# Transposing attention probabilities with DMA transfers instead of TensorE, in a four-layer block on eight cores

### Which function is being tuned?

```python
# 1: attention, 32 heads of 16, 8 key/value heads (4 queries each), rope, causal in 256 rows
qkv = x @ w_qkv.T + b_qkv
probs = softmax(where(mask, rope(q) @ rope(k).T * hd**-0.5, min))
out = (probs @ v) @ w_dense.T + b_dense
# 2: base matrix, plus the best 2 of 28 LoRA experts of rank 8
out = x @ base_W.T + sum over e of gate[e] * 2 * (x @ lora_A[e].T) @ lora_B[e].T
# 3: polynomial branch of 6 orders and a gated feed-forward of width 1248
up = x @ up_w.T;  delta = x @ gate_w.T - local_point
out = up @ local.T + sum over m of (sign^m * |delta|^m / m! * up * keep) @ fuse[m].T
out = out + (silu(x @ g.T) * (x @ u.T)) @ d.T
# 4: gated feed-forward of width 512, with biases
x1, x2 = split(x @ w12.T + b12);  out = (silu(x1) * x2) @ w3.T + b3
```

### Which lines change?

The exponentials now stay in their score bank: `exp` reads and writes it. `phi` and `plo` split the untransposed bank into one fp16 tile of 128 x 1024 (high half, low half), and SyncE then issues one DMA transpose of that tile per unit, from SBUF to SBUF, from the queue that also loads the weights. `pv` waits for the transfer. Both sides of it have three buffers. The two banks that took the transposes are score banks now, so there are four (two while tile 1's last units run, since tile 0's feed-forward needs the others). The first weight pair is loaded in two transfers, `x` of tile 1 goes first, ScalarE runs one small activation early, and the lists of all engines are in a new order. Some waits of a step changed places.

```diff
+SCORE_BANKS = (0, 1, 2, 3) * 5 + (2, 3) * 2
 SP_ORDER = """
-x.0 x.1 w.0.0 w.1.0 w.2.0 w.3.0 w.4.0 w.5.0 w.6.0 w.7.0 w.8.0 w.10.0 w.11.0 w.9.0 w.12.0 w.15.0 w.14.0 lp.0 w.13.0
+x.1 x.0 w.0.1 w.0.2 w.1.0 w.2.0 w.3.0 w.4.0 w.5.0 w.6.0 w.7.0 probt.0 probt.1 lp.0 w.8.0 probt.2 probt.3 probt.4
+w.10.0 probt.5 probt.6 probt.7 w.12.0 probt.8 probt.9 probt.10 w.11.0 w.9.0 probt.11 probt.12 w.14.0 probt.13 w.16.0
...
-        pf = sb(top, "probs", [P, PF, H], F32)
-        ph = sb(top, "probs_hi", [P, PH, H], FP16)
-        pl = sb(top, "probs_lo", [P, PH, H], FP16)
+        pr = sb(top, "probs_hi_lo", [P, PS, 2, H], FP16)
+        prT = sb(top, "probsT_hi_lo", [P, PT, 2 * KT, P], FP16)
...
             def load(i, n):
+                if i == 0:
+                    c = columns(0, n)
+                    sp.dma_start(raw[:, 0, c], w_in[0, :, c]).then_inc(s_half if n == 2 else loaded(0)[0], 16)
+                    return
...
+            def probt(u):
+                sp.wait_ge(plo_done, u + 1)
+                if u >= PT:
+                    sp.wait_ge(pv_done, u - PT + 1)
+                sp.dma_start_transpose(prT[:, u % PT, :, :], pr[:, u % PS, :, :].rearrange("p x k -> p (x k)")).then_inc(
+                    transposed(u)[0], 16)
...
             def exps(u):
...
-                    act.activation(pf[:, u % PF, :], Sb[u % 2][:, :], ACT.Exp).then_inc(exp_done, 1)
+                    act.activation(Sb[u][:, :], Sb[u][:, :], ACT.Exp).then_inc(exp_done, 1)
...
             def phi(u):
-                act.wait_ge(probt_done, u + 1)
-                if u >= PH:
-                    act.wait_ge(pv_done, u - PH + 1)
-                act.activation(ph[:, u % PH, :], PTb[u % 2][:, :], ACT.Copy).then_inc(phi_done, 1)
+                act.wait_ge(exp_done, u + 1)
+                if u >= PS:
+                    act.wait_ge(*transposed(u - PS))
+                act.activation(pr[:, u % PS, 0, :], Sb[u][:, :], ACT.Copy).then_inc(phi_done, 1)
...
             def plo(u):
                 dve.wait_ge(phi_done, u + 1)
-                dve.tensor_tensor(pl[:, u % PH, :], PTb[u % 2][:, :], ph[:, u % PH, :],
+                dve.tensor_tensor(pr[:, u % PS, 1, :], Sb[u][:, :], pr[:, u % PS, 0, :],
                                   ALU.subtract).then_inc(plo_done, 1)
...
             def scores(u):
...
-                if u >= 2:
-                    pe.wait_ge(exp_done, u - 1)
-                v = Sb[u % 2][:, :].rearrange("p (j k) -> p j k", j=2 * nj)
+                if (before := last_in_bank(SCORE_BANKS[u], u)) is not None:
+                    pe.wait_ge(plo_done, before + 1)
+                v = Sb[u][:, :].rearrange("p (j k) -> p j k", j=2 * nj)
...
-            def probt(u):
-                pe.wait_ge(exp_done, u + 1)
...
-                transposes(pe, PTb[u % 2], [pf[:, u % PF, b * P:(b + 1) * P] for b in range(4)]).then_inc(probt_done, 1)
...
             def pv(u):
                 t, p, j0, nj = unit(u)
+                pe.wait_ge(*transposed(u))
...
-                            for x, half in enumerate((ph, pl)):
-                                ins = pe.matmul(v[:, ab, j0 + j, :], half[:, u % PH, b * P:(b + 1) * P],
+                            for x in range(2):
+                                ins = pe.matmul(v[:, ab, j0 + j, :], prT[:, u % PT, KT * x + b, :],
```

More of the change, by code:

```diff
@@ L46 @@
 HALVED = (0, 1, 2)
-PF, PH = 3, 3
+PS, PT = 3, 3
 BFIRST, BREST, BDENSE, BOUT = range(4)
@@ L59, with last_in_bank @@
 SHIFTED = tuple(range(NKV))
+SCORE_BANKS = (0, 1, 2, 3) * 5 + (2, 3) * 2
+def last_in_bank(b, below=UNITS):
+    own = [u for u in range(below) if SCORE_BANKS[u] == b]
+    return own[-1] if own else None
 QHEADS = (slice(0, 8), slice(8, 24), slice(24, 32))
@@ L79 @@
+probt.14 probt.15 w.13.0 probt.16 probt.17 w.15.0 probt.18 probt.19 w.17.0 probt.20 probt.21 w.20.0 probt.22 probt.23
+w.19.0 w.18.0 w.21.0 w.22.0 w.23.0 w.24.0 w.28.0 w.26.0 w.27.0 w.25.0 w.29.0 w.31.0 w.30.0 w.32.0 w.34.0 late.0 w.33.0
+out.0.0 out.1.0
 """
 ACT_ORDER = """
-brow.0 bias.0 const.0 centre.0.0 norm.0 centre.1.0 whi.0.1 xhi.0.0 norm.1 whi.1.1 xhi.1.0 whi.1.2 whi.2.2 whi.2.1
-qhi.0.0 khi.0 whi.3.0 kkeep.0 qkeep.0.0 qhi.0.1 qhi.1.0 whi.4.0 evac.0 khi.1 exp.0 qkeep.0.1 qhi.0.2 exp.1 phi.0
@@ L84 @@
[L84 to L92, removed]
+brow.0 centre.1.0 bias.0 norm.1 centre.0.0 table.0 norm.0 whi.0.1 xhi.1.0 xhi.0.0 whi.1.1 const.0 whi.1.2 whi.2.1
@@ new lines @@
+whi.2.2 qhi.0.0 khi.0 whi.3.0 kkeep.0 qkeep.0.0 qhi.0.1 whi.4.0 evac.0 qkeep.0.1 qhi.1.0 exp.0 phi.0 qhi.0.2 exp.1
+phi.1 qkeep.0.2 exp.2 phi.2 khi.1 qkeep.0.3 exp.3 qhi.1.1 phi.3 exp.4 phi.4 kkeep.1 exp.5 qkeep.1.0 phi.5 exp.6 phi.6
+exp.7 phi.7 exp.8 qkeep.1.1 exp.9 exp.10 phi.8 whi.10.0 phi.9 evac.1 phi.10 exp.11 chi.0 whi.12.0 qhi.1.2 qkeep.1.2
+phi.11 exp.12 phi.12 qkeep.1.3 exp.13 off.0.0 phi.13 exp.14 square.0.1 xhi.0.1 phi.14 exp.15 phi.15 exp.16 exp.17
+whi.11.0 phi.16 rexp.0 exp.18 phi.17 whi.16.0 hhi.0.0 phi.18 whi.14.0 whi.13.0 exp.19 phi.19 off.0.1 exp.20 phi.20
@@ new lines @@
+exp.21 phi.21 xhi.0.2 whi.15.0 exp.22 exp.23 phi.22 orders.0 phi.23 whi.17.0 hhi.0.1 chi.1 silu.0.0 whi.18.0 off.1.0
+whi.19.0 square.1.1 xhi.1.1 hhi.0.2 whi.20.0 rexp.1 whi.21.0 hhi.1.0 whi.22.0 off.1.1 xhi.1.2 silu.0.1 whi.24.0
+whi.23.0 hhi.1.1 hhi.1.2 silu.1.0 hhi.0.3 whi.26.0 whi.27.0 whi.25.0 hhi.1.3 silu.1.1 whi.28.0 whi.29.0 hhi.0.4
+whi.30.0 silu.1.2 silu.0.2 whi.31.0 hhi.0.5 hhi.1.4 whi.32.0 hhi.1.5 xhi.0.3 whi.34.0 whi.33.0 mean.1 xhi.1.3 silu.0.3
+hhi.0.6 mean.0 silu.1.3 hhi.1.6 lastoff.0 out.0.1 lastoff.1 out.1.1
@@ L93 @@
 """
 DVE_ORDER = """
[L96 to L105, removed]
+fill.8 stats.1 stats.0 wlo.0.1 xlo.0.0 xlo.1.0 rope.0.0 klo.0 qlo.0.0 rope.0.1 rope.1.0 qlo.0.1 max.0 max.1 rope.0.2
@@ new lines @@
+max.2 max.3 qlo.0.2 plo.0 plo.1 rope.1.1 max.4 qlo.1.0 plo.2 max.5 klo.1 qlo.1.1 plo.3 plo.4 max.6 max.7 ctx.0.0 plo.5
+max.8 plo.6 max.9 plo.7 max.10 ctx.0.1 max.11 ctx.0.2 plo.8 ctx.0.3 plo.9 plo.10 rope.1.2 clo.0 max.12 max.13 qlo.1.2
+plo.11 bstat.0.0 plo.12 max.14 back.0.0 max.15 plo.13 max.16 fvar.0.1 xlo.0.1 plo.14 max.17 plo.15 route.0.0 max.18
+ctx.1.0 route.0.1 plo.16 plo.17 hlo.0.0 max.19 plo.18 bstat.0.1 max.20 plo.19 back.0.1 max.21 plo.20 fstat.0.2 plo.21
+max.22 max.23 xlo.0.2 ctx.1.1 plo.22 plo.23 powers.0.0 ctx.1.2 ctx.1.3 hlo.0.1 clo.1 powers.0.1 bstat.1.0 back.1.0
@@ L106 @@
+fvar.1.1 xlo.1.1 hmul.0.0 hlo.0.2 route.1.0 route.1.1 hlo.1.0 bstat.1.1 back.1.1 fstat.1.2 xlo.1.2 powers.1.0
+powers.1.1 hlo.1.1 hmul.1.0 hlo.1.2 hlo.1.3 hlo.0.3 hmul.1.1 hmul.0.1 hlo.0.4 hmul.0.2 hlo.0.5 hlo.1.4 bstat.0.2
+hmul.1.2 off.0.2 back.0.2 hlo.1.5 fstat.0.3 xlo.0.3 bstat.1.2 off.1.2 back.1.2 fstat.1.3 ubias.0 gbias.0 xlo.1.3
+hmul.0.3 gbias.1 hlo.0.6 ubias.1 hmul.1.3 bstat.0.3 hlo.1.6 off.0.3 back.0.3 bstat.1.3 off.1.3 back.1.3
 """
 POOL_ORDER = """
-fill.3 fill.0 ident.0 fill.4 fill.2 tri.0 fill.5 fill.1 rsf.0.0 bias.0 rsf.1.0 whi.0.2 wlo.0.2 wlo.1.1 wlo.1.2 wlo.2.1
@@ L110 @@
[L110 to L114, removed]
@@ L115 @@
-wlo.28.1 wlo.28.2 wlo.30.1 wlo.31.1 wlo.30.2 wlo.29.2 wlo.29.1 wlo.32.2 wlo.32.1 rsb.0.2 wlo.34.1 wlo.31.2 wlo.34.2
-rsb.1.2 rsf.0.3 wlo.33.1 rsf.1.3 wlo.33.2 rsb.0.3 rsb.1.3
+fill.3 fill.0 ident.0 fill.4 fill.2 tri.0 fill.5 rsf.1.0 fill.1 rsf.0.0 fill.7 whi.0.2 bias.0 wlo.0.2 wlo.1.1 wlo.1.2
+wlo.2.1 wlo.2.2 wlo.3.2 fill.6 orders.0 wlo.3.1 wlo.4.1 wlo.4.2 whi.6.0 vparts.0 wlo.6.1 whi.7.0 wlo.6.2 whi.5.0
+whi.8.0 wlo.8.2 wlo.8.1 wlo.7.2 wlo.5.1 wlo.7.1 wlo.10.1 wlo.5.2 vparts.1 wlo.12.2 wlo.10.2 rsb.0.0 wlo.12.1 whi.9.0
@@ new lines @@
+wlo.9.2 wlo.9.1 rsf.0.1 wlo.11.1 wlo.11.2 wlo.16.2 rsb.0.1 wlo.13.1 wlo.14.2 wlo.16.1 wlo.14.1 wlo.15.2 wlo.15.1
+rsf.0.2 wlo.17.2 wlo.17.1 wlo.18.2 rsb.1.0 wlo.18.1 rsf.1.1 wlo.19.1 wlo.20.1 wlo.19.2 wlo.20.2 wlo.21.1 wlo.21.2
+wlo.22.2 rsb.1.1 wlo.22.1 rsf.1.2 wlo.24.2 wlo.24.1 wlo.23.1 wlo.23.2 wlo.26.1 wlo.27.2 wlo.25.2 wlo.25.1 wlo.26.2
+wlo.27.1 wlo.28.1 wlo.29.2 wlo.28.2 wlo.30.1 wlo.30.2 wlo.29.1 wlo.31.1 rsb.0.2 wlo.32.1 wlo.31.2 wlo.32.2 rsb.1.2
+rsf.0.3 wlo.34.1 rsf.1.3 wlo.34.2 wlo.33.2 wlo.33.1 rsb.0.3 rsb.1.3
@@ L117 @@
 """
 PE_ORDER = """
[L120 to L138, removed]
+warm.0 warm.1 warm.2 warm.3 warm.4 warm.5 warm.6 warm.7 warm.8 warm.9 warm.10 warm.11 warm.12 warm.13 lntr.1.0 warm.14
@@ new lines @@
+warm.15 warm.16 lntr.0.0 warm.17 warm.18 warm.19 heads.1.0 heads.0.0 heads.0.1 heads.0.2 heads.1.1 heads.1.2 heads.0.3
+heads.0.4 heads.0.5 ktr.0 qtr.0.0 heads.0.6 heads.0.7 heads.0.8 scores.0 scores.1 qtr.0.1 heads.1.3 shift.0 scores.2
+scores.3 shift.1 qtr.0.2 shift.2 heads.1.4 heads.1.5 qtr.0.3 scores.4 scores.5 shift.3 shift.4 pv.0 pv.1 ktr.1 shift.5
+scores.6 scores.7 qtr.1.0 shift.6 qtr.1.1 pv.2 scores.8 shift.7 heads.1.6 heads.1.7 scores.9 pv.3 pv.4 scores.10
+scores.11 heads.1.8 pv.5 pv.6 pv.7 qtr.1.2 ctxtr.0 scores.12 scores.13 dense.0.0 dense.0.1 dense.0.2 dense.0.3 qtr.1.3
@@ new lines @@
+scores.14 scores.15 pv.8 pv.9 lntr.0.1 scores.16 pv.10 scores.17 pv.11 pv.12 moeh.0.0 moeh.0.1 moeh.0.2 scores.18
```

(55 more changed lines are left out.)

43 lines of the change are left out of this document (16 added, 27 removed).

### Where does the old version spend its time?

The page is one execution under the profiler, slowest core; times in us unless marked ns, Lnnn a source line. Parts: engine busy times, 40 slices in busy tenths (PEclk is TensorE's granted clock), DMA queues, the critical chain, the costliest instruction groups (busy, mean ns, idle before and its releaser), DMA issues.

```text
span 160.0 us, 3100 instructions; the slowest of 8 cores (159.0 to 160.0 us)
## 1 busy us (share of the span) xinstructions
PE 149.9 (94%) x1032; PEld 127.4 (80%) x1032; DVE 102.9 (64%) x250; ACT 99.1 (62%) x178; POOL 109.9 (69%) x117
## 2 busy tenths in 40 slices
...
GB/s 139 157 294 214 147 231 20 215 53 156 221 23 131 211 128 94 154 346 77 118 163 115 61 202 134 0 262 4 0 216 264 156 155 0 0 0 0 0 38 98
DMA packets 6222, 19.99 MB, mean 125 GB/s; under 512 B 696, under 2 KB 1336, under 8 KB 6208
## 3 DMA queue, kind: packets, MB, share of 16 engines
...
q10 hardware_dynamic: 304, 0.28, 0.6%
...
## 4 chain that ended last, share of the span: by engine, by line
PE 80%; DMA 6%; DVE 4%; ACT 3%; issue 3%; SPq 1%; POOLq 0%; POOL 0%; DVEq 0%; ACTq 0%
PE bank L960 28%; PE bank L1098 17%; PE bank L333 12%; PE bank L946 11%; DMA weights_raw<-w 6%; PE bank L1060 3%; PE bank L1020 3%; PE bank L1017 3%; PE bank L339 1%; PE bank L1162 1%; PE bank L1029 1%; DVE minus_max L735 1%; ACT probs L578 1%; SPq L384 1%; ACT kT_block_diagonal L556 1%
## 5 line engine op out<-in xcount | busy, mean ns | idle before, releaser
L446 POOL TENSOR_TENSOR weights_hi_lo<-weights_raw,weights_hi_lo 128x512 fp32r<-128x512 f32 x68 | 86.5, 1295 | 25.3 <-ACT weights_hi_lo L484 25.0
L960 PE MATMUL bank<-weights_hi_lo,xT_hi_lo 128*128 128x512 f32 x192 | 49.8, 400 | 0.0
L960 PEld LDWEIGHTS bank<-weights_hi_lo,xT_hi_lo 128*128 128x128 f32 x192 | 34.7, 188 | 7.7 <-issue 0.4
L484 ACT ACTIVATE weights_hi_lo<-weights_raw 128x1024 fp32r<-128x1024 f32 (+1 forms) x32 | 30.7, 982 | 13.4 <-DMA weights_raw<-w 6.4
L1098 PE MATMUL bank<-weights_hi_lo,hT_hi_lo 128*128 128x512 f32 (+1 forms) x114 | 30.2, 400 | 0.0
L946 PE MATMUL bank<-weights_hi_lo,xT_hi_lo 128*128 128x256 f32 x168 | 26.0, 289 | 1.3 <-ACT xT_hi_lo L522 1.3
L946 PEld LDWEIGHTS bank<-weights_hi_lo,xT_hi_lo 128*128 128x128 f32 x168 | 22.8, 188 | 2.9 <-ACT xT_hi_lo L522 1.9
L1098 PEld LDWEIGHTS bank<-weights_hi_lo,hT_hi_lo 128*128 128x128 f32 (+1 forms) x114 | 20.5, 188 | 4.2 <-ACT hT_hi_lo L610 0.2
L853 DVE TENSOR_TENSOR hT_hi_lo<-bank,hT_hi_lo 128x512 fp32r<-128x512 f32 (+3 forms) x14 | 8.2, 592 | 19.0 <-ACT hT_hi_lo L610 18.5
L735 DVE TENSOR_REDUCE minus_max<-bank 128x2 fp32r<-128x512 f32 (+1 forms) x24 | 16.1, 683 | 0.4 <-PE bank L1020 0.2
L740 DVE TENSOR_TENSOR probs_lo<-bank,probs_hi 128x512 f16<-128x512 f32 x24 | 16.2, 683 | 0.1
...
## 6 DMA issues: line engine op xcount, KB each, us to landing
...
```

The lines of the kernel that those rows point to most:

```text
L446: pool.tensor_tensor(lo, full, hi, ALU.subtract).then_inc(w_lo["pool"], 1)
L484: act.activation(hi, full, ACT.Copy).then_inc(w_hi["act"], 1)
L960: ins = pe.matmul(bank, xT[t][:, a, k * P:(k + 1) * P], weight(name, k, b), start=s == 0 and k == 0 and b == 0, stop=final and s == 3 and ...
```

### What were the times without the change?

| what | value |
|---|---|
| time, median of 3 runs | 161.86 us (161.65 to 165.9) |
| the profiled execution's own time | 161.75 us, span 160.0 us |
| TensorE busy | 149.9 us (94%) |
| GpSimd busy | 109.9 us (69%) |
| VectorE busy | 102.9 us (64%) |
| ScalarE busy | 99.1 us (62%) |
| bytes moved | 19.99 MB, 125 GB/s |
| 512 KB of weights, issue to landing (median) | 4.4 us |
| 256 KB of `x`, issue to landing | 4.5 us |
| 128 KB of output, issue to landing | 1.8 us |

### What was expected?

TensorE, busy 94% of the span, was taken to bound the kernel, with every engine full in the attention stage. Some 2.5 us there and 1 to 1.5 us in the opening, together about 3.5 off 161.9, gave 158.3 us (152.5 to 166.0).

### Did it help?

Change in run time: +11.5%.

The changed kernel takes 187.02 us (median of 10 runs, 180.09 to 193.08) where the kernel before takes 161.66 us in the same sessions. The slowest of these also had two cores at a granted clock of 0.78 and 0.79. The ratio is 1.1154, 95% interval 1.111 to 1.1199, from the two executions in which no core was held up in its opening (180.1 and 180.7 us). In most executions one to three of the eight cores lose another 5 to 8 us near the start, which is why the plain median lies above what the ratio says; the last two experiments explain this part. The forecast was 158.3 us.

The account below looks back on a forecast made before the run.

Parts of the forecast that it names:

- TensorE's 10.6 us: Attention stage: four transposes per unit, 0.44 us on the chain, 24 times, leave TensorE; filling all would give near 151 us.
- One reading: Attention stage: each of the 24 score units costs ScalarE two exponentials of 0.49 us and a 0.61 us high part.
- Slack and two more score banks: Attention stage: ScalarE's and VectorE's slack allows some 2.5 us; four score banks remove short waits for a bank.
- Half a weight pair first: Opening: half the first weight pair, asked for first, may land 1 to 1.5 us sooner.
- The 9.59 us load: Opening: the first weights were said to land 9.59 us after their issue, with everything starting behind them.
- A trip of 4.5 us with three places: Attention stage: three buffers, a 4.5 us DMA round trip and 1.3 us of splitting allow a unit every 1.9 us.
- today's pace: Attention stage: a unit every 1.9 us, 24 units in about 46 us, taken as the pace before the change.
- the rival: Attention stage: 6 to 7 us trips, 2.5 us or more per unit, stage 12 us longer; slower by over 2%: 0.28.
- the slow case: Attention stage 12 us longer with 6 to 7 us trips; TensorE lacks filler for about half, kernel takes 168 us.

Follow-up runs that it names:

- the last two experiments: GpSimd waits once for VectorE's first low-part subtraction: added to the changed kernel, 180.27 us; added to the changed kernel without its transfers, 165.28 us.

### Why was the prediction wrong?

It said 158.3 us, 2% faster, and gave 28% to a slowdown of over 2%. The kernel became 11.5% slower in the executions in which no core was held up in its opening, and its plain median went from 161.7 to 187.0 us. Of these 25 us, the transfers make 15, a hold-up in the opening of some cores 7, and the rest of the change (new orders, four banks, transposes gone from TensorE) 4, where a gain was forecast.

**The main cause is the DMA transposes themselves.** With all 24 transfers left out (and six places for the probabilities in place of three) the kernel takes 165.3 us, with them 180.3 us: 15 us. Both kernels have a wait that removes the hold-up described below. The transfers stretch the attention stage. On one core the last value matmul starts at 68.9 us before and 83.9 us after, and what follows takes 90 us in both; so each microsecond lost in the stage is lost at the end. Carrying the bytes is the smaller part. With plain copies of the same 256 KB on the same queue behind the same waits, the transfers cost 2.7 us in the times of the slowest core, and turning them into transposes added 12.4 us; on the cores that were not held up it was 4.7 and 9.9 us. A transposed 256 KB takes 1.93 us of the 16 DMA engines (136 GB/s), a plain one 0.74 us, if the weight loads beside them take the same in each kernel, and SyncE needs 1.26 us or more to issue it in place of 0.47 us. With weights in the same queue the DMA share of each 10 us stands at 0.77 to 1.24 from 30 to 90 us on one core (0.39 to 0.48 before, from 30 to 60 us). How the cost of the transposing divides between the rate of the DMA engines and SyncE's slow issue was not separated: with half the bytes about half of the transfers' loss (7 us) came back, but that kernel was still slower than the plain copies of twice the size, by 5.4 us (2.6 us on the cores not held up). Five places in place of three, tried on the half-size transfers, gave 2.4 us.

The page "Advanced Engine Details and Errata" of the Trainium skill, section "X-Bar Transpose (TRN2)", says that transposing DMAs on this chip run as fast as ordinary ones. These runs disagree: 1.93 us against 0.74 us for the same bytes between the same two tiles.

Step by step:

- *All engines are full in the attention stage, so most of TensorE's 10.6 us can't be used.* The runs bear this out, and none of it could be used. Without transposes of either kind the kernel takes 165.3 us, 4 us more than before. TensorE is busy 7.39 of 10 us from 30 to 40 us there, VectorE 9.81 and ScalarE 9.87. The last value matmul comes at 72 us, where it came at 69 us before the change, and the tail keeps its 90 us. One reading was too high for 8 of the 24 units: tile 0's take one exponential of 0.60 us, not two of 0.49 us.
- *Slack and two more score banks give 2.5 us.* This step failed: the part of the change without its transfers gives nothing back and costs 4 us. Whether that is the new orders, the tie of a score bank to the low part of its old unit, or the granted clock (0.84 in one of the stretches of 10 us, 1.00 in all of them before) was not isolated.
- *Half a weight pair first makes the opening 1 to 1.5 us shorter.* It failed. The 9.59 us load read from the chain was issued at 2.86 us and landed at 12.45 us, and was not the first pair's: ScalarE worked on its first weights from 9.0 to 9.4 us on. The half pair brings this to 8.2 to 8.9 us, but GpSimd's bias step then stands ahead of the work that TensorE needs, and the first value matmul starts at 26.3 us (26.1 us before, same core).
- *A trip of 4.5 us with three places just holds today's pace; only 6 to 7 us would break it.* This is the step that failed and turned the sign. The trip was sized well, 3.9 to 5.0 us in the median of each core. The pace was not: a unit took (83.9 - 26.3) / 24 = 2.4 us on core 4, where the forecast had 1.9 us. Its 1.9 us were not today's pace either, since before the change the value matmuls run from 26.1 to 68.9 us, 1.8 us a unit. The rule behind it, trip and splitting divided by three places, does not set the pace: with half-size transposes the trip was about 3 us and the rule gives 1.4 us, but a unit took 2.2 us, and five places in place of three won only 2.4 us in all. With plain copies, at the same places and waits, 10 us of the stage came back. So what the rule left out is what a transposing transfer takes from the things it shares: 1.93 us of the DMA engines in place of 0.74 us, and 1.26 us or more of SyncE's queue, where three in a row took 4.6 to 5.9 us with weight loads behind them, and single trips took up to 8 us. The slowdown was named as the rival, by the way it came, a slower pace that stretches the stage; but it was tied to a trip of 6 to 7 us, and its pace of 2.5 us came at a trip of 4.6 us (in the medians of the cores not held up, (87.2 - 27.0) / 24 = 2.5 us). The rival's sum was also off: 2.5 us in place of 1.9 us is 14 us over 24 units, not 12.
- *In the slow case TensorE would hide half of the loss.* It hid none. The stage grew by 15 us on a core whose span grew by 14.6 us.

**A second loss, in the opening of some cores: 7 us of the median.** In most executions one to three cores lose 5 to 8 us, from about 9 us on: one subtraction of VectorE, 0.7 us long by itself, took up to 7.9 us, while GpSimd ran an addition and a row of subtractions back to back. It did so only on cores where GpSimd's addition began first (13 of 40 cores traced). Making GpSimd wait once for that subtraction brought the changed kernel from 187.0 to 180.3 us, and the kernel without transfers from 171.9 to 165.3 us. The prediction didn't have it, and the trace of the kernel before shows little of it: there the same subtraction takes 0.69 to 1.21 us, and GpSimd has a gap after one instruction.
